# Message sums of a graph network: turns of 24 steps instead of 32, one step's rows fetched by byte offset, chunks of 192 columns

## The diff under test

A turn has 24 steps: GpSimd gathers 23, and SyncE and ScalarE fetch the 24th row by row. There are 65 turns and, behind them, 3 steps of GpSimd alone, 1563 in all. The register of a row holds a byte offset (node number times 1024, worked out once in the planning stage into `row_offset`), and the rows are fetched through a byte view of the source. Rows are fetched in two batches of 32 registers; the first load stands ahead of the wait for the slot, and the next turn's column is fetched between the batches. The indices of GpSimd's gathers are copied by VectorE instead of ScalarE. A chunk has 192 columns, and there are 65 of them.

```diff
-TURN = 32
+TURN = 24
 FETCHED = TURN - 1
-HALVES = ((0, 16), (16, FETCHED))
+HALVES = ((0, 12), (12, FETCHED))
 TURN_BANKS = 4
 TURN_ONEHOTS = 8
-TURNS = -(-EDGE_TILES // TURN)
+TURNS = EDGE_TILES // TURN
+STEPS_LEFT = EDGE_TILES - TURNS * TURN
 SHARE = P // 2
-ROW_BATCH = 16
-assert TURN % TURN_BANKS == 0 and TURN % TURN_ONEHOTS == 0 and SHARE % ROW_BATCH == 0
+ROW_BATCH = 32
+ROW_BYTES = C * 4
+assert TURN % TURN_BANKS == 0 and TURN % TURN_ONEHOTS == 0 and SHARE == 2 * ROW_BATCH
+assert 0 < STEPS_LEFT <= TURN_BANKS and STEPS_LEFT <= HALVES[0][1] and NODES_PAD * ROW_BYTES < 1 << 24
 ALL_ROUNDS = EDGE_ROWS // RING
-Z_COLS = 256
+Z_COLS = 192
 Z_CHUNKS = TURNS
 Z_REST = NODES - (Z_CHUNKS - 1) * Z_COLS
-Z_AT = 16
+Z_ROOM = 256
+Z_AT = 12
 Z_PRODUCT = Z_AT + TURN_BANKS
 Z_STATS = Z_PRODUCT + 4
-assert 0 < Z_REST <= Z_COLS and Z_STATS < TURN
+assert 0 < Z_REST <= Z_ROOM and Z_COLS <= Z_ROOM and Z_STATS < TURN
...
+                if (a, c1) == (0, K):
+                    dve.wait_ge(s_out, g + 1)
+                    dve.tensor_scalar(t["row_offset"][:], t["edge_src"][:, FETCHED:FETCHED + TURNS * TURN + 1:TURN],
+                                      float(ROW_BYTES), None, ALU.mult)
...
+        source_bytes = source.rearrange("(a n) c -> a (n c)", a=1).bitcast(U8)
         block = ctx.enter_context(nc.Block())
 
         def fetch_column(eng, b, turn):
 
             with nc.allow_non_contiguous_dma(reason="one word of each partition"):
                 eng.dma_start(row_index[0:1, b, :],
-                              t["edge_src"][b * SHARE:(b + 1) * SHARE, bass.ds(turn * TURN + FETCHED, 1)]
+                              t["row_offset"][b * SHARE:(b + 1) * SHARE, bass.ds(turn, 1)]
                               ).then_inc(s_column[b], 16)
 
+        def load_offsets(eng, regs, b, batch):
+
+            eng.load(regs, row_index[0:1, b, batch * ROW_BATCH:(batch + 1) * ROW_BATCH])
+
+        def fetch_batch(eng, regs, b, batch):
+
+            for n in range(ROW_BATCH):
+                first = bass.RuntimeValue.of_register_unchecked(regs[n]).with_bounds(
+                    min_val=0, max_val=(NODES_PAD - 1) * ROW_BYTES)
+                row = b * SHARE + batch * ROW_BATCH + n
+                eng.dma_start(messages[row:row + 1, FETCHED, :].bitcast(U8), source_bytes[0:1, bass.ds(first, ROW_BYTES)]
+                              ).then_inc(s_row[b], 16)
+
         def fetch_rows(eng, regs, b, turn):
 
             gate(eng, s_column[b], turn * 16 + 16, passed)
-            for first in range(0, SHARE, ROW_BATCH):
-                eng.load(regs, row_index[0:1, b, first:first + ROW_BATCH])
-                for n in range(ROW_BATCH):
-                    node = eng.snap(regs[n], min_val=0, max_val=NODES_PAD - 1)
-                    row = b * SHARE + first + n
-                    eng.dma_start(messages[row:row + 1, FETCHED, :], source[bass.ds(node, 1), :]
-                                  ).then_inc(s_row[b], 16)
+            load_offsets(eng, regs, b, 0)
+            gate(eng, s_multiplied, (turn + 1) * TURN, passed)
+            fetch_batch(eng, regs, b, 0)
+            load_offsets(eng, regs, b, 1)
             fetch_column(eng, b, turn + 1)
+            fetch_batch(eng, regs, b, 1)
 
         @block.sync
         def _(sp):
             regs = [sp.alloc_register(f"{name}_row{n}") for n in range(ROW_BATCH)]
             fetch_column(sp, 0, 0)
             with sp.Fori(0, TURNS) as i:
-
-                gate(sp, s_multiplied, (i + 1) * TURN, passed)
                 fetch_rows(sp, regs, 0, i)
 
             sp.wait_ge(s_column[0], 16 * (TURNS + 1))
-            sp.wait_ge(s_added, TURN_BANKS + TURNS * TURN)
+            sp.wait_ge(s_added, TURN_BANKS + EDGE_TILES)
 
         @block.scalar
         def _(act):
-            def copy_indices(turn, first, end):
-
-                act.activation(indices[:, first:end], t["edge_src"][:, bass.ds(turn * TURN + first, end - first)],
-                               ACT.Copy).then_inc(s_index, 1)
-
             regs = [act.alloc_register(f"{name}_row{n}") for n in range(ROW_BATCH)]
-            for first, end in HALVES:
-                copy_indices(0, first, end)
             fetch_column(act, 1, 0)
 
             def add_bias(chunk):
@@ -765,32 +777,28 @@
                     act.activation(sums[:, co, bass.ds(chunk * Z_COLS, Z_COLS)], z[:, co, :], ACT.Identity,
                                    bias=t["columns"][:, 0, co:co + 1]).then_inc(s_z_biased, 1)
 
-            def turn_of(i, with_chunk):
-
-                gate(act, s_multiplied, (i + 1) * TURN, passed)
+            fetch_rows(act, regs, 1, 0)
+            with act.Fori(1, TURNS) as i:
                 fetch_rows(act, regs, 1, i)
-                for first, end in HALVES:
-
-                    gate(act, s_multiplied, (i + 1) * TURN + end, passed)
-                    copy_indices(i + 1, first, end)
-                    if first == 0 and with_chunk:
-                        add_bias(i - 1)
-
-            turn_of(0, False)
-            with act.Fori(1, TURNS) as i:
-                turn_of(i, True)
+                add_bias(i - 1)
             act.wait_ge(s_column[1], 16 * (TURNS + 1))
 
         @block.gpsimd
         def _(pool):
+            def gather(k):
+                pool.indirect_dma_start(messages[:, k, :], None, source,
+                                        bass.IndirectOffsetOnAxis(ap=indices[:, k:k + 1], axis=0)
+                                        ).then_inc(s_message[k], 16)
+
             with pool.Fori(0, TURNS) as i:
                 for half, (first, end) in enumerate(HALVES):
 
                     gate(pool, s_index, i * 2 + half + 1, passed)
                     for k in range(first, end):
-                        pool.indirect_dma_start(messages[:, k, :], None, source,
-                                                bass.IndirectOffsetOnAxis(ap=indices[:, k:k + 1], axis=0)
-                                                ).then_inc(s_message[k], 16)
+                        gather(k)
+            pool.wait_ge(s_index, TURNS * 2 + 1)
+            for k in range(STEPS_LEFT):
+                gather(k)
 
         @block.tensor
         def _(pe):
@@ -809,9 +817,9 @@
                                          start=(k == 0), stop=(k == CG - 1))
                 last.then_inc(s_z, 1)
 
-            def turn_of(i, with_chunk):
-
-                for k in range(TURN):
+            def turn_of(i, steps, with_chunk):
+
+                for k in range(steps):
                     n = i * TURN + k
                     if k == Z_PRODUCT and with_chunk:
                         product_of(i - 1, i)
@@ -832,9 +840,10 @@
             pe.sem_inc(s_multiplied, TURN)
             pe.sem_inc(s_z_stats, CG)
             pe.sem_inc(s_z_biased, CG)
-            turn_of(0, False)
+            turn_of(0, TURN, False)
             with pe.Fori(1, TURNS) as i:
-                turn_of(i, True)
+                turn_of(i, TURN, True)
+            turn_of(TURNS, STEPS_LEFT, False)
...
+            def copy_indices(turn, half):
+
+                first, end = HALVES[half]
+                dve.tensor_copy(indices[:, first:end], t["edge_src"][:, bass.ds(turn * TURN + first, end - first)]
+                                ).then_inc(s_index, 1)
+
+            def turn_of(i, steps, with_chunk):
+
+                for k in range(steps):
                     n = i * TURN + k
                     if k == Z_STATS and with_chunk:
                         statistics(i - 1)
@@ -870,14 +885,23 @@
                     dve.tensor_tensor(where, where,
                                       partial[:, k % TURN_BANKS, 0:C].rearrange("p (g n) -> p g n", g=CG),
                                       ALU.add).then_inc(s_added, 1)
+                    if steps < TURN:
+                        continue
                     build(k % TURN_ONEHOTS, n + TURN_ONEHOTS).then_inc(s_onehot, 1)
 
+                    for half, (first, end) in enumerate(HALVES):
+                        if k == end - 1:
+                            copy_indices(i + 1, half)
+
+            for half in range(len(HALVES)):
+                copy_indices(0, half)
             dve.sem_inc(s_added, TURN_BANKS)
             for k in range(TURN_ONEHOTS):
                 build(k, k).then_inc(s_onehot, 1)
-            turn_of(0, False)
+            turn_of(0, TURN, False)
             with dve.Fori(1, TURNS) as i:
-                turn_of(i, True)
+                turn_of(i, TURN, True)
+            turn_of(TURNS, STEPS_LEFT, False)
```

More of the change, by code:

```diff
@@ L24 @@
 U32 = mybir.dt.uint32
+U8 = mybir.dt.uint8
 P = 128
@@ L940, in normalize_sums @@
         product = sb("product", [P, CG], F32)
-        z = ps("z", [P, CG, Z_COLS], F32)
+        z = ps("z", [P, CG, Z_ROOM], F32)
         s_z = sem("s_z")
@@ L1975, in kernel_program @@
             "columns": sb("columns", [P, 5, CG], F32),
+            "row_offset": sb("row_offset", [P, TURNS + 1], I32),
```

## The computation

```python
def _hconv(x, src, dst, ew, w1, b1, w2, b2, g, b):
    h = jax.nn.relu(x @ w1 + b1)
    msg = ew[:, None] * h[src]                                    # 200000 x 256
    agg = jax.ops.segment_sum(msg, dst, num_segments=x.shape[0])  # 12500 x 256
    h = agg @ w2 + b2
    return jax.nn.relu(_bn(h, g, b))
```

## Where the time went without the edit

| | |
|---|---|
| median of 3 runs | 5319.62 us |
| the profiled execution | 5317.19 us, span 5315.5 us |
| TensorE busy | 4159.8 us (78%) |
| VectorE busy | 3128.5 us (59%) |
| ScalarE busy | 827.6 us (16%) |
| GpSimd busy | 3817.4 us (72%), 2879.3 of it in the 3038 gathers of the sums |
| row-by-row DMAs | 6272 on SyncE, 6272 on ScalarE |
| granted TensorE clock, mean | 0.751 of full |

### One profiled run, no edit

The page is one execution under the profiler, slowest core; times in us unless marked ns, Lnnn a source line. Parts: engine busy times, 40 slices in busy tenths (PEclk is TensorE's granted clock), DMA queues, the critical chain, the costliest instruction groups (busy, mean ns, idle before and its releaser), DMA issues. The chain is left out here.

```text
span 5315.5 us, 129318 instructions
## 1 busy us (share of the span) xinstructions
PE 4159.8 (78%) x20156; PEld 3520.5 (66%) x20157; DVE 3128.5 (59%) x8739; ACT 827.6 (16%) x1935; POOL 3817.4 (72%) x3833
## 2 busy tenths in 40 slices
PE   6778778778778786677777878777877487499998
PEld 5566666666666665566666666666666376499998
DVE  6555555555555555555555555565555665466665
ACT  3200000000000001400000000000000464345444
POOL 2577777777777775677777777777777377477777
PEclk9776776777776766867777676777777655799999
DMA  5433333333333333333333333333333264455554
GB/s 157 129 108 108 108 108 108 108 108 108 108 108 108 108 108 85 100 107 108 108 108 108 108 108 108 108 108 108 108 108 108 76 149 108 110 78 78 78 78 74
DMA packets 360680, 560.51 MB, mean 105 GB/s; under 512 B 128513, under 2 KB 254113, under 8 KB 360482
## 3 DMA queue, kind: packets, MB, share of 16 engines
q0 software_dynamic: 192864, 454.73, 33.0%
q1 hardware_dynamic: 134434, 85.69, 6.0%
q10 hardware_dynamic: 33312, 19.33, 1.3%
HBM read 478.91 MB, written 80.47 MB: 105 GB/s over the span
## 5 line engine op out<-in xcount | busy, mean ns | idle before, releaser
L791 POOL DMA_INDIRECT c_messages<-h,c_indices x3038 | 2879.3, 948 | 950.2 <-issue 919.8
L827 PE MATMUL c_partial<-c_onehot,c_messages 128*128 128x128 f32 x12544 | 2771.8, 372 | 834.0 <-DMA c_messages<-h,c_indices 440.7
L827 PEld LDWEIGHTS c_partial<-c_onehot,c_messages 128*128 128x128 f32 x12544 | 2270.7, 260 | 1337.9 <-issue 734.7
L870 DVE TENSOR_TENSOR sums<-sums,c_partial 128x256 f32 x3136 | 1322.0, 422 | 1581.7 <-PE c_partial L827 1533.8
L843 DVE TENSOR_SCALAR c_onehot<-iota,edge_dst,edge_w 128x128 f32<-128x128 f32 x3152 | 1154.7, 367 | 14.4 <-PEq L104 14.3
L753 ACT ACTIVATE c_indices<-edge_src 128x16 int32 (+1 forms) x200 | 42.9, 215 | 3699.8 <-PE c_partial L827 3169.2
L1765 POOL DMA_INDIRECT out<-ffn_result,ffn_table x210 | 335.0, 1595 | 90.4 <-issue 36.0
L1806 PE MATMUL ffn_ps<-ffn_xT,ffn_w_tile 128*128 128x256 f32 x1680 | 381.4, 380 | 0.0
L1806 PEld LDWEIGHTS ffn_ps<-ffn_xT,ffn_w_tile 128*128 128x128 f32 x1680 | 312.1, 191 | 38.3
L1748 POOL DMA_INDIRECT ffn_rows<-tokens,ffn_table x218 | 235.8, 1082 | 73.8 <-issue 64.0
L807 PE MATMUL c_z<-sums,w 128*128 x768 | 265.4, 508 | 0.0
(11 more groups left out here) (181 smaller groups left out, 2549.6 us busy)
## 6 DMA issues: line engine op xcount, KB each, us to landing
c_messages<-h SPq DMA_DIRECT2D x6272, 1.0 KB
c_messages<-h ACTq DMA_DIRECT2D x6272, 1.0 KB
c_messages<-h,c_indices POOLq DMA_INDIRECT x3038, 2.8
pi_x<-in_x SPq DMA_DIRECT2D x14, 896.0 KB
h<-pi_h ACTq DMA_DIRECT2D x14, 896.0 KB
rt_x<-in_x SPq DMA_DIRECT2D x14, 896.0 KB
out<-rt_x SPq DMA_DIRECT2D x14, 896.0 KB
tokens<-rt_tokens SPq DMA_DIRECT2D x14, 896.0 KB
```

What stands on the lines that cost most here:

```text
L791: pool.indirect_dma_start(messages[:, k, :], None, source, bass.IndirectOffsetOnAxis(ap=indices[:, k:k + 1], axis=0)).then_inc(s_message[k ...
L827: last = pe.matmul(partial[:, k % TURN_BANKS, g * P:(g + 1) * P], messages[:, k, g * P:(g + 1) * P], onehot[:, k % TURN_ONEHOTS, :], start ...
L870: dve.tensor_tensor(where, where, partial[:, k % TURN_BANKS, 0:C].rearrange("p (g n) -> p g n", g=CG), ALU.add).then_inc(s_added, 1)
```

## On the chip

Change in run time: +2.0%.

The changed kernel takes 5424.87 us, median of 8 runs (5420.35 to 5427.84), against 5320.98 us for the kernel before (8 runs, 5318.46 to 5322.78): ratio 1.0195, 95% interval 1.0184 to 1.0206. It is 104 us slower. The profiled execution has a span of 5429.0 us.

The account below looks back on a forecast made before the run. GpSimd's gathers were taken to bound both message-sum layers: 21 fewer per layer at 1.25 us, 53 us in all off the kernel before, gives 5267 us, if the row fetch keeps up. Forecast 5268 us, range 5255 to 5335 us.

Parts of the forecast that it names:

- The gain: Message-sum layers, GpSimd: 1498 gathers instead of 1519 per layer, 21 fewer at 1.25 us, 53 us for both layers.
- the rest lies beside the path: VectorE's two small index copies per turn and the 192-column chunks add no time, since VectorE and TensorE wait between steps.
- The issue: Row-by-row fetch on SyncE: stride falls from 0.417 to 0.33 us, or 0.26 without the MOVE; 64 strides 21.3 or 16.9 us.
- The load of 32 registers: Row-by-row fetch: one such load inside the cycle, twice 1.23 us, estimated from the 16-register load.
- the landing of the last row: End of the row-fetch cycle: landing takes 2.8 us.
- The cycle: Row-by-row fetch per turn: 28.4 us with the MOVE, 23.9 without; both fit GpSimd's 28.8 us, the first barely.
- 1.2 forecast for both: End of the row-fetch cycle: product and gate together take about 1.2 us.
- its strongest way to the other side: Row fetch: stride stays near 0.417 us, cycle 33.7 us, GpSimd waits each turn, kernel near 5900 us; slower overall 0.19.

## Looking back

### Why the prediction was wrong

**The main cause.** The turn is no longer set by GpSimd but by the cycle of the row-by-row fetch, which takes 30.0 us where 23 gathers take 28.8 us. With 8 of 64 rows left out on each of the two queues, from the second turn of a layer on, and everything else of the change in place, the turn went to 28.8 us and the kernel took 5263.8 us, 161 us less than the changed kernel; 128 turns times the 1.22 us (30.04 less 28.82) that each got shorter are 156 us. With turns of 28 steps, where 27 gathers take 33.8 us and hide the same cycle, the kernel that computes everything took 5294.8 us, 0.9951 of the time before.

**The gain was right, as what it would be if GpSimd set the pace.** The forecast was 21 gathers of 1.25 us fewer per layer, 53 us in all, and 5267 us. The kernel with 8 rows fewer on each queue took 5263.8 us, and one in which ScalarE issued no rows from the second turn on took 5264.0 us.

**That the rest lies beside the path was right.** VectorE's index copies and the 192-column chunks were said to lie beside the path, and in those same two kernels, which have them and all 65 turns, next to nothing was lost to them: GpSimd waited for the copies for 6.7 and 8.5 us in 600. In the changed kernel GpSimd waits for the index copies (30 us in 600), but that is the rows' delay handed on: TensorE stands still for 13 us a turn for `c_messages<-h`, VectorE waits for TensorE, and its copies come late.

**The issue was forecast closely.** A stride of 0.33 us with the MOVE kept was forecast; 0.326 us was measured, and the MOVE did stay. The load of 32 registers took 2.05 us on SyncE (2.46 us forecast, twice that of 16). The 62 strides and the break between the two batches of 32 rows (3.1 us) sum to 23.3 us, where 21.3 + 2.5 + 0.5 = 24.3 us was forecast: 1.0 us too much, which hid part of the error below.

**The step that failed is the landing of the last row.** The sum had 2.8 us for it, the landing of GpSimd's gathers, a different kind of DMA, in the kernel before, where rows were issued every 0.42 us. In the changed kernel SyncE's last row landed 5.0 us after its issue: 2.2 us more on a path with 0.4 us to spare. It was the rate that made 2.8 us too little, since in the kernel before the rows themselves landed after 2.0 us (SyncE) and 2.2 us (ScalarE). The cycle was forecast at 28.4 us (its terms add up to 28.3); with what was measured it reads

```
62 strides of 0.326         20.2
break between batches        3.1   (load of 32 registers 2.05, column 0.50, gaps)
SyncE's last row lands       5.0   (2.8 forecast)
ScalarE's lands after it     0.2   (not in the forecast)
landing to first product     0.1   } 1.2 forecast for both
product, gate, next issue    1.4   }
                            30.0   measured turn 30.04
```

The failure was of the direction the prediction named as its strongest way to the other side, a row cycle over 28.8 us, but it came by another term: the stride was not the one at fault. And the price of missing by a little was there to be reckoned: each 0.1 us of a turn over GpSimd's 28.8 us costs 130 x 0.1 = 13 us, so 0.4 us of slack out of 28.8, in a sum of estimates, didn't support a chance of 0.74 for a faster kernel.

**Why rows land late.** They pile up: the faster issue meets what behaves as one server that three streams share. With the stride put back to 0.41 us by a multiplication ahead of each DMA, SyncE's last row landed 2.1 us after its issue (though the kernel took 5719 us, as the issue itself got longer; ScalarE's rows were all issued 1.8 us before SyncE's last, which helps too). At 0.326 us, with the gathers left out, it landed after 2.7 us; with ScalarE's rows left out and the gathers kept, after 1.6 us; with the gathers' bytes cut to a quarter but their number kept, after 4.7 us. So the number of transfers in the three streams counts and their bytes hardly do.

The landings that the trace records after the last issue of a turn show the server's pace. Without the gathers a row lands every 0.18 us on the two queues together (252 gaps, all 0.179 to 0.188 us), while they issue one every 0.163 us. A batch of 32 rows on each queue is issued in 10.1 us (31 strides of 0.326) and needs 64 x 0.18 = 11.5 us, so its last row stands about 1.4 us behind; this is an estimate from those figures. With the gathers, in the changed kernel, the gaps are 0.18 us too, but for one in eight, which is 0.36 us, as if a gather took a place in between. That the gathers do so is read from these gaps and not shown by a run of its own.

The kernel before issued more slowly, one row every 0.20 us on both queues together, and after every 16 rows it stopped for a register load of 1.23 us. SyncE then still waited for the slot, the last row's landing included, for about 5.5 us a turn:

```profile
SPq L87 <- PE c_partial L827: 88.5, 16, 6.4
```

The change took away both the slack and the pauses.

### What to carry to other kernels

When an engine's work is shortened, look first at what runs beside it with a period of its own, and add that period up from its own rows: a landing time read at another rate of issue is not a row of it. Treat a loop of "issue, land, use, issue again" as a server with a queue, since issuing faster gives back part of what it saves as a later landing: here a stride of 0.326 instead of 0.410 us saved 5.2 us of issue in a turn, and the turn got 2.25 us shorter. Where two periods come out within 2% of each other, their order isn't known before they are measured; turns of 28 steps instead of 24 kept 26 of the 53 us that were hoped for, where 24 lost 104.

### What the runs showed of the hardware

The DMA of one row of 1 KB is served by less than the whole set of DMA engines. The landings that the trace records for a gather show it: 16 increments each, of which 15 come within about 0.3 us. The figures that follow are for 1000 to 1600 us, by the rows issued in the 3 us ahead of a gather's first increment. The sixteenth follows the fifteenth by 0.03 us (median) in the kernel before where no row DMA was issued, by 0.2 us where at least 13 were, and in the changed kernel by 2.2 us where at least 13 were, 3.2 us at most in all. With ScalarE's rows left out it follows by 0.03 us, 0.18 us at most, though SyncE issues on: one of the sixteen servers of a gather is late, and only while both queues fetch rows. The Trainium skill, DMA: Bandwidth & Descriptors, in "Why a DMA increments its semaphore by 16 and not by 1", says that a DMA from SyncE or ScalarE runs on k of the 16 engines by the shape of its access patterns, k = 1 for a scalar, on the lowest-numbered ones, whichever of the two issues it. The trace agrees with k = 1 here: it records a row's DMA as one element of 1024 bytes, 213 rows of ScalarE's queue moved 0.22 MB, one packet of 1 KB for each, and one increment of a gather's sixteen is late. In "Queues, rings and completion order" of the same page the Trainium skill says that an engine takes turns between the queues that have work for it, packet by packet. The trace agrees: at the end of a turn the landings of SyncE's and ScalarE's rows alternate but for one pair, 0.18 us apart, so that one queue gets a row done every 0.36 us. No run here read an engine's number.

The share of the two row queues in the DMA time, 1.2% and 1.3% of sixteen engines in the changed kernel (1200 to 1300 us), gives no warning of this: were it all on one engine, it would be 40% of that one, and the gathers' 35.8% come on top. By their landings, 128 rows at 0.18 us take 23 us of a turn of 30.

Why a row takes 0.18 us of the server, when its packet of 1 KB is recorded with 0.046 us (median), stays open.

Registers cost, too: one FUSED_REGOPS of 35 ns more ahead of each row's DMA, and nothing else changed, took the stride of a row from 0.326 to 0.410 us, and a load of 32 registers took 2.05 us where one of 16 took 1.23 us.
